# A two-layer graph network: eight more groups of the skip part held on chip, eight gathers placed in layer 1

## The edit

Sixteen groups are kept in `uo` as before (KEPT), and the ring has 24 slots (DEEP). Slots 16 to 23 take groups 0 to 7; SyncE loads them from `g_table` at the end of layer 2, once TensorE has made its last sums there, over the room of `got`, `normed` and `same`. The last stage works in the order of KEPT and loads the skip part of 15 groups in place of 23. Of the 152 gathers of `x_rows`, GpSimd asks 69 in the count in place of 73, and 8 in the first two groups of layer 1, behind a semaphore of their own that VectorE waits for from group 2 on. GpSimd no longer waits for `x_rows_in` at the end of the node stage; VectorE does at its first `x_edges`. `x_positions` stands ahead of the first `edges`, and TensorE's look-up for group 2 goes from its group 0 to its group 1.

```diff
--- before.py
+++ after.py
@@ -44,13 +44,17 @@
 X_RUNS = ((3, 0, 2), (8, 2, 2))
 XT = len(X_AT)
 X_TILES = (NG - 1) * XT
-X_EARLY, X_LATE, X_BATCH = 66, 7, 7
-DEEP = 16
+X_EARLY, X_LATE, X_BATCH = 67, 2, 7
+X_MORE = (4, 4)
+X_NODES = X_TILES - sum(X_MORE)
+KEPT, REFILLED = 16, 8
+DEEP = KEPT + REFILLED
 ZW = 132
 EPS = 1e-5
 MAGIC = float(0x5F3759DF)
 NEWTON = 3
 RSQRT_STEPS = 1 + 3 * NEWTON
+PARTS = (range(0, 4), range(4, 7), range(7, 10))
 assert NG * K == T and NG % 3 == 0 and NG % 2 == 1 and PAIRS > 2 and UNITS * UNIT == K and UNITS == 2
 assert RING % OUT_RING == 0 and OUT_RING % 2 == 0 and NG % 2 == 1 and 2 < NG % RING < RING
 assert AHEAD <= RING - 2 and RING % BATCH == 0 and DEEP % SUMS_RING == 0 and DEEP < NG
@@ -263,21 +267,24 @@
 
         x_rows_stack = ctx.enter_context(ExitStack())
         x_rows = x_rows_stack.enter_context(nc.sbuf_tensor("x_rows", [P, X_TILES, D], F32))
-        x_rows_in, x_rows_asked = sem("x_rows_in"), sem("x_rows_asked")
+        x_rows_in, x_rows_asked, x_more_in = sem("x_rows_in"), sem("x_rows_asked"), sem("x_more_in")
 
         def x_tile(h, m):
 
             return (h - 1) * XT + m
 
+        def fetch_x_row(pool, which, **asked):
+
+            col = (1 + which // XT) * K + X_AT[which % XT]
+            return pool.indirect_dma_start(x_rows[:, which, :], None, x[:, :],
+                                           bass.IndirectOffsetOnAxis(dst_i[:, col:col + 1], axis=0), **asked)
+
         def fetch_x_rows(pool, at, many):
 
-            end = min(at + many, X_TILES)
+            end = min(at + many, X_NODES)
             for which in range(at, end):
-                col = (1 + which // XT) * K + X_AT[which % XT]
                 asked = {"engine_sem": x_rows_asked} if which == end - 1 else {}
-                pool.indirect_dma_start(x_rows[:, which, :], None, x[:, :],
-                                        bass.IndirectOffsetOnAxis(dst_i[:, col:col + 1], axis=0), **asked
-                                        ).then_inc(x_rows_in, 16)
+                fetch_x_row(pool, which, **asked).then_inc(x_rows_in, 16)
             return at < end
 
         nodes_1_stack = ctx.enter_context(ExitStack())
@@ -542,7 +549,6 @@
             @block.gpsimd
             def _(pool):
                 nodes_1.pool_program(pool)
-                pool.wait_ge(x_rows_in, 16 * X_TILES)
 
             @block.scalar
             def _(act):
@@ -691,6 +697,10 @@
                                 gather(g, b, k + 1, units(tiles)[k + 1], n)
                             elif size(g + 1)[0]:
                                 gather(g + 1, 1 - b, 0, units(size(g + 1)[0])[0], size(g + 1)[1])
+                            if isinstance(g, int) and g < 2 and k == 0:
+                                at = X_NODES + sum(X_MORE[:g])
+                                for which in range(at, at + X_MORE[g]):
+                                    fetch_x_row(pool, which).then_inc(x_more_in, 16)
                             pool.wait_ge(sums_added, g * (K * 16) + (k * UNIT * 16 + 16))
                             pool.sem_inc(added, 1)
                             if isinstance(g, int) and g == 0:
@@ -786,6 +796,8 @@
                     def x_edges(h, i, b):
 
                         dve.wait_ge(x_spread_in[b], i * (16 * XT) + (16 * XT if b else 0))
+                        if not isinstance(h, int) or h > 1:
+                            dve.wait_ge(x_more_in, 16 * sum(X_MORE))
                         nodes = x_spread[:, b, :]
                         steps.link(nc.vector.tensor_scalar(x_main[:, :], nodes, first_node[:, :], None, ALU.is_ge))
                         steps.link(nc.vector.scalar_tensor_tensor(out=x_main[:, :], in0=nodes, scalar=end_node[:, :],
@@ -825,9 +837,9 @@
                     other = junk[:, 0, 0:T + 1]
                     steps.link(nc.vector.tensor_tensor(other, src_f[:, :], dst_f[:, :], ALU.not_equal))
                     steps.link(nc.vector.tensor_tensor(ew[:, :], ew[:, :], other, ALU.mult))
+                    x_positions()
                     edges(0, 0, 0, K, P)
-                    x_positions()
-                    dve.wait_ge(x_rows_in, 16 * X_TILES)
+                    dve.wait_ge(x_rows_in, 16 * X_NODES)
                     x_edges(1, 0, 1)
                     groups(dve, group, 2 * (6 + 4 + (ln_steps - 1)))
                     steps.link(nc.vector.tensor_copy(rest[:, :], b2e[:, :]))
@@ -895,8 +907,10 @@
                                     last = nc.tensor.matmul(to, same[0:n, b, k, at:at + n], got[0:n, b, unit[later], :],
                                                             start=(later == m), stop=(later == len(unit) - 1))
                             last.then_inc(summed, 1)
+                        if isinstance(g, int) and g < 2:
+                            look_up(g + 1)
                         if isinstance(g, int) and g == 0:
-                            look_up(1)
+                            return
                         if with_x(g + 2):
                             look_up(g + 2)
 
@@ -924,15 +938,14 @@
                     return ph.enter_context(nc.semaphore(f"{name}_2"))
 
 
-                PARTS = (range(0, 4), range(4, 7), range(7, 10))
                 TURNS = len(PARTS)
                 FIRST_BLOCK = [sum(len(q) * (len(q) + 1) // 2 for q in PARTS[:k]) for k in range(TURNS + 1)]
                 BLOCKS = FIRST_BLOCK[TURNS]
                 assert TURNS % 2 == 1 and PARTS[-1][-1] == K - 1
-                got = buf("got", [P, 2, K, ZW])
+                got = over_u("got").rearrange("p (b k d) -> p b k d", b=2, k=K)
                 sums = buf("sums", [P, 2, K, D])
                 spread = buf("spread", [P, K * P], I32)
-                same = buf("same", [P, 2, BLOCKS * P])
+                same = over_u("same").rearrange("p (b c) -> p b c", b=2)
                 dup = buf("dup", [P, K])
                 gather_at, sums_at = buf("gather_at", [P, 2, K], I32), buf("sums_at", [P, 2, K], I32)
                 key = buf("key", [P, 2, K])
@@ -953,7 +966,7 @@
                 waited = flag("waited")
                 ea = buf("ea", [DE, 2, K * P])
                 hidden = buf("hidden", [P, 2, 4 * P])
-                normed = buf("normed", [P, 2, K, D])
+                normed = over_u("normed").rearrange("p (b k d) -> p b k d", b=2, k=K)
                 message = buf("message", [P, 2, 4, D])
                 st, small = buf("st", [P, 2 * K, 6]), buf("small", [P, 4, 2 * K])
                 coef, eps_d = buf("coef", [P, 2, 2, 2 * K]), buf("eps_d", [P, 2 * K])
@@ -1012,8 +1025,8 @@
 
                 def keep_u(sp, g, b):
 
-                    if isinstance(g, int) and NG - DEEP <= g < NG:
-                        sp.dma_start(uo[:, g - (NG - DEEP), :, :], un[:, b, :, :]).then_inc(u_stored[b], 16)
+                    if isinstance(g, int) and NG - KEPT <= g < NG:
+                        sp.dma_start(uo[:, g - (NG - KEPT), :, :], un[:, b, :, :]).then_inc(u_stored[b], 16)
                     else:
                         tiles, n = size(g)
                         sp.dma_start(node_rows(g_table, g, tiles), un[0:n, b, 0:tiles, :]).then_inc(u_stored[b], 16)
@@ -1047,10 +1060,13 @@
                             sp.sem_inc(waited, 1)
                             sp.dma_start(ea[:, b, held], attr_t[:, at]).then_inc(ea_in[b], 16)
 
-                    groups(sp, group, first=1, last=(NG - DEEP) // 2)
+                    groups(sp, group, first=1, last=(NG - KEPT) // 2)
                     for g in (NG - 1, NG):
                         sp.wait_ge(u_ready, g + 2)
                         keep_u(sp, g, g % 2)
+                    sp.wait_ge(summed, (NG + 1) * TURNS + 2)
+                    for slot in range(KEPT, DEEP):
+                        sp.dma_start(uo[:, slot, :, :], node_rows(g_table, slot - KEPT, K)).then_inc(u_in[slot], 16)
                     for b in range(2):
                         sp.wait_ge(u_stored[b], 16 + 16 * len(range(b, NG + 1, 2)))
 
@@ -1328,7 +1344,18 @@
         nodes_1_stack.close()
         edge_layer_1()
         x_rows_stack.close()
-        uo = sb("uo", [P, DEEP, K, D])
+        blocks_2 = sum(len(part) * (len(part) + 1) // 2 for part in PARTS)
+        layer_2_room = {"got": 2 * K * ZW, "normed": 2 * K * D, "same": 2 * blocks_2 * P}
+        assert sum(layer_2_room.values()) >= REFILLED * K * D
+        u_room = sb("u_room", [P, KEPT * K * D + sum(layer_2_room.values())])
+        uo = u_room[:, 0:DEEP * K * D].rearrange("p (s k d) -> p s k d", s=DEEP, k=K)
+
+        def over_u(name):
+
+            names = list(layer_2_room)
+            at = KEPT * K * D + sum(layer_2_room[n] for n in names[:names.index(name)])
+            return u_room[:, at:at + layer_2_room[name]]
+
         u_in = [sem(f"u_in{slot}") for slot in range(DEEP)]
         edge_layer_2()
 
@@ -1353,7 +1380,7 @@
             turned, hid_ready = flag("turned"), flag("hid5_ready")
```

(4 more changed lines are left out.)

## What the kernel has to compute

```python
# x (50000, 128), src and dst (50000,), dst sorted, edge_attr_50 (50000, 50), edge_weight (50000,)
h = relu(layernorm(x))
# layer 1: deg = count of src; w = deg^-0.5[src] * edge_weight * deg^-0.5[dst], 0 where src == dst
x = x + segment_sum(w[:, None] * h[dst], src) + (1 / deg)[:, None] * h        # 1/deg is 0 where deg is 0
h = relu(layernorm(x))
# layer 2
messages = h[src] * (silu(edge_attr_50 @ We1 + be1) @ We2 + be2)
agg = segment_sum(messages, dst)
out = x + h + silu(agg @ Wn1 + bn1) @ Wn2 + bn2
```

## Where the time went without the edit

| what | us |
|---|---|
| time, median of 3 runs | 2904.13 (2904.05 to 2905.67) |
| profiled execution: its time | 2899.29 |
| profiled execution: its span | 2897.5 |
| VectorE's last instruction of the count ends | 133.93 |
| first instruction of the node stage | 141.39 |
| first instruction of layer 1 | 347.79 |
| last product of layer 2 starts on TensorE | 2697.73 |
| last add into `m_table` starts on GpSimd | 2722.67 |
| first load of the last stage is issued | 2731.58 |

### Profiler output for the unedited kernel

The page is one execution under the profiler, slowest core; times in us unless marked ns, Lnnn a source line. Parts: engine busy times, 40 slices in busy tenths (PEclk is TensorE's granted clock), DMA queues, the critical chain, the costliest instruction groups (busy, mean ns, idle before and its releaser), DMA issues. The chain is left out here.

```text
span 2897.5 us, 35761 instructions
## 1 busy us (share of the span) xinstructions
PE 1383.3 (48%) x6912; PEld 1072.4 (37%) x6912; DVE 1762.5 (61%) x7260; ACT 959.2 (33%) x2284; POOL 2289.3 (79%) x2035
## 2 busy tenths in 40 slices
PE   6400045555445554554355445544554455445396
PEld 3300034444334443444333323333333333333396
DVE  8899676767667667676365455545554555454254
ACT  7687511011111110111044334433433344334264
POOL 8676678888888888888778888888888888887695
PEclk9855576666776767767667777777777777777699
DMA  4199745555555555555355555555555555555499
GB/s 159 35 386 414 274 78 100 98 93 99 87 104 99 87 101 99 91 99 91 63 128 123 107 106 119 116 104 107 124 111 107 103 125 110 105 104 107 133 419 391
DMA packets 251627, 398.69 MB, mean 138 GB/s; under 512 B 39004, under 2 KB 174106, under 8 KB 251576
## 3 DMA queue, kind: packets, MB, share of 16 engines
q1 hardware_dynamic: 113976, 294.00, 28.9%
q0 software_dynamic: 137600, 104.17, 28.2%
HBM read 216.81 MB, written 170.72 MB: 134 GB/s over the span
## 5 line engine op out<-in xcount | busy, mean ns | idle before, releaser
L703 POOL DMA_INDIRECT z_table<-sums,sums_at x391 | 635.0, 1624 | 132.5 <-issue 128.3
L1086 POOL DMA_INDIRECT m_table<-sums,sums_at x391 | 626.4, 1602 | 137.6 <-issue 116.8
L895 PE MATMUL head_p<-got,same 128*128 128x128 f32 x2186 | 349.3, 334 | 448.9 <-DMA got<-g_table,gather_at 448.9
L1309 PE MATMUL part_sums<-same,message 128*128 128x128 f32 (+4 forms) x782 | 269.7, 495 | 567.0 <-DVE message L1172 567.0
L895 PEld LDWEIGHTS head_p<-got,same 128*128 128x128 f32 x2186 | 343.7, 249 | 474.2 <-DMA got<-g_table,gather_at 274.5
L1065 POOL DMA_INDIRECT got<-z_table,gather_at x391 | 388.5, 994 | 120.4 <-issue 116.4
L1309 PEld LDWEIGHTS part_sums<-same,message 128*128 128x128 f32 (+1 forms) x782 | 170.1, 232 | 714.9 <-issue 637.0
L907 PE MATMUL dis_p<-dis_all,x_hot 128*128 128x391 f32 x304 | 195.1, 818 | 310.8 <-DVE x_hot L793 310.8
L1220 ACT ACTIVATE normed<-got,coef 128x128 f32<-128x128 f32 x391 | 154.7, 480 | 541.0 <-DVE coef L161 541.0
L684 POOL DMA_INDIRECT got<-g_table,gather_at x239 | 252.5, 1057 | 72.9 <-issue 70.4
L742 DVE SCALAR_TENSOR_TENSOR junk<-spread,key,before 128x128 bf16<-128x128 int32 (+4 forms) x391 | 236.9, 606 | 0.0
(11 more groups left out here) (173 smaller groups left out, 3143.6 us busy)
## 6 DMA issues: line engine op xcount, KB each, us to landing
z_table<-zt SPq DMA_DIRECT2D x39, 660.0 KB, 10.1
zr<-z_table SPq DMA_DIRECT2D x39, 660.0 KB, 7.5
rows_n<-in_x SPq DMA_DIRECT2D x39, 640.0 KB, 11.7
g_table<-gt SPq DMA_DIRECT2D x39, 640.0 KB, 10.2
spread<-in_src_by_tile SPq DMA_DIRECT2D x78, 320.0 KB, 3.8
m_table<-zeros SPq DMA_DIRECT2D x78, 320.0 KB, 4.5
mn<-m_table SPq DMA_DIRECT2D x39, 640.0 KB, 12.1
out<-uo SPq DMA_DIRECT2D x39, 640.0 KB, 13.4
```

Of the source, the lines that this page charges most:

```text
L703: pool.indirect_dma_start(z_table[:, :], bass.IndirectOffsetOnAxis(sums_at[0:n, b, j:j + 1], axis=0), sums[0:n, b, j, :], None, compute_op ...
L895: last = nc.tensor.matmul(to, same[0:n, b, k, at:at + n], got[0:n, b, unit[later], :], start=(later == m), stop=(later == len(unit) - 1))
L1086: pool.indirect_dma_start(m_table[:, :], bass.IndirectOffsetOnAxis(sums_at[0:n, b, j:j + 1], axis=0), sums[0:n, b, j, :], None, compute_op ...
L1309: last = nc.tensor.matmul(part_sums[:, 0:cols], message[0:n, (b + k) % 2, later, :], same[0:n, b, at:at + cols], start=(later == len(part) ...
```

## Measured

Change in run time: -0.57%.

The changed kernel took 2886.78 us (median of 6 runs, 2884.94 to 2890.09), the kernel before 2903.81 us beside it (2899.69 to 2905.67). The ratio is 0.9943, with a 95% interval of 0.9933 to 0.9952: faster by 17 us in the medians. The forecast was 2896.5 us, 2889 to 2904; the sign was right, the size too small.

The account below looks back on a forecast made before the run. The prediction took the kernel after layer 2 to be bound by the DMA engines. Its terms, -12.5 + 4 + 1 = -7.5 us, gave 2896.5 us, between 2889 and 2904.

Parts of the forecast that it names:

- 12.5 us from the last stage: Last stage, after layer 2: 8 of 101 DMA transfers, 5.24 MB at 419 GB/s, go from the path, saving 12.5 us.
- 4 us given back in the drain: Drain of layer 2: two GpSimd waits for landings fall under full queues, 2 us more each, 4 us lost.
- 1.1 us at the end of the count: Count's end: 5 gathers leave; GpSimd ended at 135.07 us, VectorE at 133.93, so 1.1 us gained.
- 4 us at the end of the node stage: Node stage's end: four gathers leave, with stores nearly out when GpSimd's last gather ends; about 4 us gained.
- 6.2 us for the gathers in layer 1, as VectorE has slack: Layer 1: first four late gathers cost 1 us, second four 5.2 us; VectorE's later norm of group 2 meets slack.
- The net of the gathers: Count, node stage and layer 1 together: moving the gathers nets +1 us, that is 1 us slower.
- The rival forecast of a slower end: Drain adds held up 10 us and a layer 1 second-group gap of 8 us: 2910 us; slower given 0.07.

Follow-up runs that it names:

- The pair of the table: The two profiled executions, kernel before and changed kernel, set side by side by instants; they took 2899.29 and 2888.19 us.
- the second measurement: The changed kernel, no edit, measured again beside the kernel before: 2885.22 us against 2899.32, ratio 0.9957 (0.9944 to 0.9970).

## Review

### Why the forecast came out too small

The forecast was 7.5 us faster. The first measurement gave 17 us, the second 12.5 (ratio 0.9957).

Two terms for the gathers were wrong, in opposite directions. Moving 8 of them was forecast to cost 1 us in all; measured alone it gave 4.3 us. Layer 1 was to start 5.1 us earlier (1.1 at the end of the count, 4 at the end of the node stage) and started 12.54 us earlier; of that, layer 1 was to take back 6.2 us and took 11.6, because VectorE was said to have slack for a late norm and in the first groups it has none. The larger head start made the forecast too small, and the larger loss behind it hid a good part of that. Against the 11.9 us of the two parts measured one by one, the forecast was 5.3 us short on the gathers and 0.9 us over on the skip part; the rest of the 17 us stays open (last point below).

The main cause of the gain is the last stage, which is bound by DMA. With 8 of 101 transfers of 640 KB gone and the rate unchanged at 419 GB/s in its middle it fell from 165.92 to 153.05 us, 12.87 us. The drain of layer 2 (the last adds, behind TensorE's last sums) gave 5.11 of them back. Both repeat: over eight traces the last stage took 152.9 to 153.1 us with the 8 loads moved and 165.8 to 165.9 without, and the drain's adds 30.4 to 30.8 us with full-size loads there and 25.4 to 25.7 with none or with a tenth of their data. With the ring of 24 slots and its 8 early loads alone the kernel was 7.6 us faster, with the gathers' part alone 4.3 us.

- **12.5 us from the last stage.** Right: 12.87. TensorE is busy 134 us of the 153 in that stage, where the forecast had reckoned 129; DMA still set its length.
- **4 us given back in the drain.** Right in mechanism: it was 5.11. The forecast laid 2 us on each of two waits. One wait, 2.76 us before, took it all (7.82 us); the next stayed at 2.59, as the loads were through by about 2711 us. With a tenth of the bytes in the same 8 loads the first was 2.55 us. The Trainium skill ("DMA: Bandwidth & Descriptors", "Queues, rings and completion order") says that a DMA engine takes turns between its queues packet by packet, so GpSimd's adds should be slowed by another queue's bulk load and not stopped. The trace agrees: from 2700 to 2707 us GpSimd's queue moved 482 packets beside 499 of the loads' queue, and GpSimd went on at 2708.82 us, when the loads' traffic still had over 1 us to run. The order in which an engine took the packets no run here shows.
- **1.1 us at the end of the count.** This step was mis-sized: it was 6.64 us. The forecast set GpSimd's end (135.07 us) against VectorE's (133.93) as if leaving the block cost both the same. The next block began 6.0 to 6.3 us after GpSimd's last gather in each trace, but, once GpSimd was done earlier, only 1.05 us after VectorE's last instruction. GpSimd was not 1.1 us but some 6.4 us behind (141.39 against 133.93 + 1.05). One side of this stood in the trace before: 6.31 us ahead of GpSimd's first instruction of the node stage. VectorE's 1.05 us did not, as it stood waiting there for 7.50 us. What fills GpSimd's 6 us no run shows. With the gathers as before and only the ring changed the node stage began at 141.33 us, with only the gathers moved at 134.72.
- **4 us at the end of the node stage.** It was 5.90. GpSimd's last gather came 10.50 us earlier (6.64 of it from the count), and the idle time from there to layer 1 fell from 9.08 to 7.03 us, which fits that GpSimd no longer waits for the rows to land; that wait alone was not varied.
- **6.2 us for the gathers in layer 1, as VectorE has slack.** This is the step whose reasoning failed. The forecast had seen that VectorE's part of the layer norm of group 2's x rows would come some 15 us late against the layer (it was 14.4: 389.10 us in place of 387.22, in a layer that began 12.54 us earlier) and put the cost of that at nothing. The 12.54 us of head start were down to 0.97 at group 1's first add, 11.6 us lost. GpSimd's own issues of the second four cost 5 us, as forecast, but behind them stood a wait of 10.97 us in place of 5.51. VectorE stood 16.90 us for the late gathers; group 2's norm on ScalarE hung on it; and that norm stands in ScalarE's order ahead of the copy of group 1's sums, which GpSimd needs. So the slack that VectorE was given did not exist in the first two groups. With all 8 gathers in group 0 the wait moved to group 2 (10.60 us) and the kernel took 2887.56 us, no better: TensorE's look-up for group 2, which VectorE needs, stood behind group 1's sums, and these wait for GpSimd's gathers too. With that look-up put back ahead of group 1's sums as well, the kernel took 2877.13 us, 8.1 us under the changed kernel beside it. That is what the two ties cost.
- **The net of the gathers.** The forecast was 1 us slower; measured alone it was 4.3 us faster (1.2 to 6.4 by the interval). Group 1's first add came at 398.33, 396.80, 396.27 and 398.20 us in four traces with the gathers moved, 397.4 in the mean, and at 399.30 and 401.21 in two without, 400.3 in the mean: 2.9 us. The pair of the table, with its 0.97 us, is at the low end of that.
- **What stays open.** The parts sum to 11.9 us and the second measurement gave 12.5 by its ratio. The two measurements' intervals overlap, so the rest may be noise. The other 4 to 5 us of the first measurement's 17 come with the kernel before, which took 2903.8 us there and 2898.9 and 2899.3 in the other two, while the changed one took 2886.8 and 2885.2. No part of the change was found to which they belong; why the kernel before ran longer there was not found out. The traces can't settle so small a part: from group 1's first add to the drain, where these kernels differ in next to nothing, the same six executions took 2293.7 to 2298.7 us. The four with the gathers moved took 2293.7 to 2295.5, the two without 2297.7 and 2298.7; whether that is the change or chance, two traces don't show.

The rival forecast of a slower end (adds held up by 10 us and a gap of 8 us) had the right places (5.1 us in the drain, and a wait longer by 5.5 us in layer 1) but too large sizes, and it kept the forecast's 5 us for the earlier start of layer 1, which was 12.5. Luck had a part in how near the forecast came: in the gathers an error of 7.4 us in the head start and one of 5.4 us in what layer 1 took back partly cancelled.

### What to carry to other kernels

At the end of a block compare, for each engine, its last instruction plus its own way out, read from the idle time ahead of the next block's first instruction: here GpSimd, ending with gathers, needed some 6 us and VectorE 1 us. When work moves into the first groups of a pipelined loop, follow every engine's order there and not the slack of the steady state: one late input can stand ahead of another group's output in an engine's order, and here removing one such tie won nothing while a second remained. A load that is put into a quiet stretch is not free where an engine waits there for small transfers to land: look for each such wait (here one grew by 5 us beside 5.24 MB of loads, for 12.9 us saved).

### What the runs showed of the hardware

- From the end of GpSimd's last gather of the count to its first instruction of the next block it took 6.31 and 6.32 us in the two traces where GpSimd left last, and 5.99 or 6.00 in the six where VectorE ended 5 us after GpSimd; VectorE's own gap was 1.05 us in these six. The two ways out end together there, so which of them set the start was not told apart.
- With eight 640 KB loads in the queues (share 1.03 in the changed kernel's trace), GpSimd's longest wait in the drain for adds to land was 7.55 to 7.82 us in five traces; without them, or with loads of 64 KB, 2.52 to 2.76 us.
- The kernel before moved by 4.9 us between measurements, while the changed one moved by 1.6, so a part of 0.2% had to be measured beside the kernel before.
